# Experts of two MoE layers: plain fp32 products in place of products of two fp32r parts, and weights loaded one stage ahead

## The edit

The rows and the weights are no longer split: one plain fp32 matmul stands where three fp32r ones stood, in both products of both layers. The splits of GpSimd, ScalarE and VectorE go; ScalarE alone copies the transposed rows out of PSUM. The weights of layer 0 are loaded by the queue of SyncE during `route0`, straight to their place. The weights and biases of layer 1 are loaded by the same queue during `project1` (11.5 MB), no longer in `moe`.

```diff
+            def fetch(x):
+                for dst, src in zip((w1, w2), expert_weights(I, 0, x, FF0)):
+                    e.dma_start(dst[:, x], src).then_inc(w_in, 16)
+
             load(0)
             for dst, src in consts:
                 e.dma_start(dst, src).then_inc(loaded, 16)
             load(1)
+            fetch(EXPERTS)
             for i in range(BLOCKS):
+                fetch(i)
...
-            def fetch(x):
-                for raw, src in zip((raw1, raw2), expert_weights(I, 0, x, FF0)):
-                    e.dma_start(raw[:, x % 2], src).then_inc(w_in[x % 2], 16)
-
-            def split(x):
-                e.wait_ge(w_in[x % 2], 32 * (x // 2 + 1))
-                e.tensor_copy(w1[:, HI, x], raw1[:, x % 2])
-                e.tensor_copy(w2[:, HI, x], raw2[:, x % 2]).then_inc(w_hi, 1)
-                e.wait_ge(w_hi, x + 1)
-                e.tensor_tensor(w1[:, LO, x], raw1[:, x % 2], w1[:, HI, x], ALU.subtract)
-                e.tensor_tensor(w2[:, LO, x], raw2[:, x % 2], w2[:, HI, x], ALU.subtract).then_inc(w_lo, 1)
-                if x + 2 < 1 + EXPERTS:
-                    e.wait_ge(w_lo, x + 1)
-                    fetch(x + 2)
-
-            fetch(0)
-            fetch(1)
-            split(0)
             for i in range(BLOCKS):
-                split(i + 1)
...
-        xT = s.sb("xT", [P, 2, 2, CH, P], F32R)
+        xT = s.sb("xT", [P, 2, CH, P])
         sg = s.sb("sg", [P, 2, FF0]) if shared else None
         h = s.sb("h", [P, 2, FC * P])
-        hT = s.sb("hT", [P, 2, 2, FC, P], F32R)
+        hT = s.sb("hT", [P, 2, FC, P])
...
-            if not shared:
-                e.dma_start(b1[:], I["b1"].rearrange("x f -> (x f)").partition_broadcast(P)).then_inc(bias_in, 16)
-                e.dma_start(b2[:], I["b2"].rearrange("x f -> (x f)").partition_broadcast(P)).then_inc(bias_in, 16)
...
                 x = chosen["hidden"]
-                if not shared:
-                    e.wait_ge(w_lo, x + 1)
-                    e.sem_inc(passed, 1)
-                e.wait_ge(xhi, n + 1 + 2)
-                e.wait_ge(xlo, n + 1 + 2)
+                e.wait_ge(xT_ok, n + 1 + 2)
                 e.wait_ge(h_ok, n + 1)
-                for i, (px, pw) in enumerate(PRODUCTS):
-                    for c in range(CH):
-                        m = e.matmul(pH[j][:], xT[:, j, px, c, :],
-                                     w1[:, pw, bass.ds(x, 1), c, :].rearrange("p x f -> p (x f)"),
-                                     start=(i == 0 and c == 0), stop=(i == len(PRODUCTS) - 1 and c == CH - 1))
+                for c in range(CH):
+                    m = e.matmul(pH[j][:], xT[:, j, c, :], w1[:, bass.ds(x, 1), c, :].rearrange("p x f -> p (x f)"),
+                                 start=(c == 0), stop=(c == CH - 1))
                 m.then_inc(hid, 1)
...
                 x = chosen["output"]
-                e.wait_ge(hthi, n + 1 + 2)
-                e.wait_ge(htlo, n + 1 + 2)
+                e.wait_ge(hT_ok, n + 1 + 2)
                 e.wait_ge(y_out, n + 1)
                 for f in range(FC):
-                    for i, (ph, pw) in enumerate(PRODUCTS):
-                        m = e.matmul(pY[j][:], hT[:, j, ph, f, :],
-                                     w2[:, pw, bass.ds(x, 1), f, :].rearrange("p x d -> p (x d)"),
-                                     start=(f == 0 and i == 0), stop=(f == FC - 1 and i == len(PRODUCTS) - 1))
+                    m = e.matmul(pY[j][:], hT[:, j, f, :], w2[:, bass.ds(x, 1), f, :].rearrange("p x d -> p (x d)"),
+                                 start=(f == 0), stop=(f == FC - 1))
                 m.then_inc(y_ps, 1)
...
-            def high(_, r, k, phase):
+            def take(_, r, k, phase):
                 n, j = r * RING + k, k % 2
                 e.wait_ge(turned, n + 1 + RING)
                 e.wait_ge(hid, n + 1)
-                e.activation(xT[:, j, HI], pX[j][:], ACT.Copy).then_inc(xhi, 1)
+                e.activation(xT[:, j], pX[j][:], ACT.Copy).then_inc(xT_ok, 1)
...
-            def low(_, r, k, phase):
-                n, j = r * RING + k, k % 2
-                e.wait_ge(xhi, n + 1 + 2)
-                e.tensor_tensor(xT[:, j, LO], pX[j][:], xT[:, j, HI], ALU.subtract).then_inc(xlo, 1)
...
-            def low_hidden(_, r, k, phase):
-                n, j = r * RING + k, k % 2
-                e.wait_ge(hthi, n + 1 + 2)
-                if shared:
-                    e.tensor_tensor(hT[:, j, LO], pT[j][:], hT[:, j, HI], ALU.subtract).then_inc(htlo, 1)
-                else:
-                    e.scalar_tensor_tensor(hT[:, j, LO], pT[j][:], 0.0, hT[:, j, HI], ALU.max,
-                                           ALU.subtract).then_inc(htlo, 1)
...
-def project1(nc, I, scr, ident, G):
+def project1(nc, I, scr, ident, G, w1, w2, b1, b2):
...
+            def fetch(x):
+                for dst, src in zip((w1, w2), expert_weights(I, 1, x, FF1)):
+                    e.dma_start(dst[:, x], src).then_inc(w_in, 16)
+
             load(0)
             for dst, src in consts:
                 e.dma_start(dst, src).then_inc(loaded, 16)
             load(1)
+            for dst, name in ((b1, "b1"), (b2, "b2")):
+                e.dma_start(dst[:].rearrange("p x f -> p (x f)"), I[name].rearrange("x f -> (x f)").partition_broadcast(P)
+                            ).then_inc(w_in, 16)
             for i in range(BLOCKS):
+                fetch(i)
...
         with ExitStack() as weights:
-            w1 = sb(weights, "w1", [P, 2, 1 + EXPERTS, CH, 2 * FF0], F32R)
-            w2 = sb(weights, "w2", [P, 2, 1 + EXPERTS, FF0 // P, DIM], F32R)
+            w1 = sb(weights, "w1", [P, 1 + EXPERTS, CH, 2 * FF0])
+            w2 = sb(weights, "w2", [P, 1 + EXPERTS, FF0 // P, DIM])
             route0(nc, I, scr, ident, G, w1, w2)
-            moe(nc, I, scr, ident, "e0", w1, w2, G, 0)
-        project1(nc, I, scr, ident, G)
+            moe(nc, I, scr, ident, "e0", w1, w2, None, None, G, 0)
         with ExitStack() as weights:
-            w1 = sb(weights, "w1_1", [P, 2, EXPERTS, CH, FF1], F32R)
-            w2 = sb(weights, "w2_1", [P, 2, EXPERTS, FF1 // P, DIM], F32R)
-            moe(nc, I, scr, ident, "e1", w1, w2, G, 1)
+            w1 = sb(weights, "w1_1", [P, EXPERTS, CH, FF1])
+            w2 = sb(weights, "w2_1", [P, EXPERTS, FF1 // P, DIM])
+            b1 = sb(weights, "b1", [P, EXPERTS, FF1])
+            b2 = sb(weights, "b2", [P, EXPERTS, DIM])
+            project1(nc, I, scr, ident, G, w1, w2, b1, b2)
+            moe(nc, I, scr, ident, "e1", w1, w2, b1, b2, G, 1)
```

More of the change, by code:

```diff
@@ L7 @@
 BF16 = mybir.dt.bfloat16
-F32R = mybir.dt.float32r
 U32 = mybir.dt.uint32
@@ L28 @@
 PARTS = 3
-HI, LO = 0, 1
-PRODUCTS = ((HI, HI), (HI, LO), (LO, HI))
 HEADS1, HD1 = 4, 64
@@ L995, in route0 @@
     with Stage(nc, "rt") as s:
-        FC = FF0 // P
         ND = 3
@@ L1007, in route0 @@
         nxT = s.sb("nxT", [P, CH, BLK])
-        raw1 = s.sb("raw1", [P, 2, CH, 2 * FF0])
-        raw2 = s.sb("raw2", [P, 2, FC, DIM])
         slots = Slots(s, G, ND)
@@ L1025, in route0 @@
         dve = s.sem("dve")
-        w_in = [s.sem(f"w_in{j}") for j in range(2)]
-        w_hi, w_lo = s.sem("w_hi"), s.sem("w_lo")
+        w_in = s.sem("w_in")
         b = s.block()
@@ L1065, in _ @@
                     load(i + 2)
+            e.wait_ge(w_in, 32 * (EXPERTS + 1))
             for j in range(2):
@@ L1218, in _, with moe @@
             slots.all_scattered(e)
-def moe(nc, I, scr, ident, name, w1, w2, G, layer):
+def moe(nc, I, scr, ident, name, w1, w2, b1, b2, G, layer):
     shared = layer == 0
@@ L1248, in moe @@
         turned = s.sem("turned")
-        xhi, xlo = s.sem("xhi"), s.sem("xlo")
+        xT_ok = s.sem("xT_ok")
         hid = s.sem("hid")
@@ L1253, in moe @@
         hturned = s.sem("hturned")
-        hthi, htlo = s.sem("hthi"), s.sem("htlo")
+        hT_ok = s.sem("hT_ok")
         y_ps = s.sem("y_ps")
@@ L1257, in moe @@
         stored = [s.sem(f"stored{j}") for j in range(2)]
-        bias_in = s.sem("bias_in")
         dve, gate_in, gate_out = s.sem("dve"), s.sem("gate_in"), s.sem("gate_out")
         passed = s.sem("passed")
-        w_in = [s.sem(f"w_in{j}") for j in range(2)]
-        w_hi, w_lo = s.sem("w_hi"), s.sem("w_lo")
         b = s.block()
@@ L1295, in _ @@
                 e.wait_ge(stored[j], 16 * (NB // 2) + 16)
-        @b.gpsimd
-        def _(e):
-            if shared:
[L1300 to L1315, removed]
-                    e.wait_ge(w_lo, x + 1)
-                    fetch(x + 2)
         @b.tensor
@@ L1339, in turn @@
                 e.wait_ge(x_in[k], 16 * (r + 1))
-                e.wait_ge(xhi, n + 1)
-                e.wait_ge(xlo, n + 1)
+                e.wait_ge(xT_ok, n + 1)
                 for c in range(CH):
@@ L1348, in hidden @@
                 x = chosen["hidden"]
-                if not shared:
-                    e.wait_ge(w_lo, x + 1)
-                    e.sem_inc(passed, 1)
```

(40 more changed lines are left out.)

## The program it belongs to

```python
# layer 0, on xf = rmsnorm(x + attention), 4096 x 256, hidden width 256
rw = softmax(xf @ Wr.T + expert_bias); topw, topi = top_k(rw, 2); topw = softmax(topw)
shared = (silu(xf @ sW1.T) * (xf @ sW3.T)) @ sW2.T
h = silu(einsum('td,efd->etf', xf, eW1)) * einsum('td,efd->etf', xf, eW3)
eo = einsum('etf,edf->etd', h, eW2)
moe_out = shared + einsum('te,etd->td', combine, eo)
# layer 1, on xn = layernorm(x), hidden width 512
for j in range(8):
    h = relu(einsum('bsh,hf->bsf', x, w1[j]) + b1[j])
    y = einsum('bsf,fh->bsh', h, w2[j]) + b2[j]
    out = out + comb[..., j:j + 1] * y
```

## The kernel as it stood

| | us |
|---|---|
| device time, median of 3 | 3942.95 (3940.7 to 3944.44) |
| the profiled execution: its time, its span | 3942.99, 3941.2 |
| PE busy, whole span | 3124.8 (79%) |
| 2900 to 2950, inside `moe` of layer 0: PE, DVE, ACT, POOL busy; clock | 46.41, 18.83, 22.86, 0; 1.00 |
| 3550 to 3600, inside `moe` of layer 1: PE, DVE, ACT, POOL busy; clock | 48.17, 28.39, 12.40, 0; 1.00 |
| 2750 to 2800, inside `route0`: PE, DVE, ACT, POOL busy; clock | 33.03, 28.43, 20.21, 36.58; 0.76 |
| `route0`, the last four split instructions of GpSimd (L1201 to L1205): start of the first, start of the next scatter (L959) | 2816.36, 2821.80 |
| `route0`, a 128x32 compare of VectorE (L901, two instructions) with GpSimd splitting, and without | 1.30, 0.30 |
| `project1`, 3250 to 3300: busy share of the DMA engines | 0.70 |
| `moe` of layer 1: issue of the two bias loads, first instruction that waited for them | 3401.00, 3412.71 |

### Profiler output for the unedited kernel

One profiled execution on the slowest core, in us unless ns is written; L12 is line 12 of the kernel. 1 busy time (PEld: TensorE's weight loads), 2 busy tenths in 40 slices (PEclk: granted clock), 3 DMA queues, 4 the chain that ended last, 5 costly groups with the idle time before them and its releaser, 6 DMA issues. The chain is left out here.

```text
span 3941.2 us, 81715 instructions
## 1 busy us (share of the span) xinstructions
PE 3124.8 (79%) x22944; PEld 2123.5 (54%) x22945; DVE 2963.3 (75%) x5345; ACT 2438.9 (62%) x4282; POOL 2523.9 (64%) x1424
## 2 busy tenths in 40 slices
PE   7838877777788787788888788866499966599899
PEld 4525544455455555455555555545477744488666
DVE  4449999999999999999999999945533346355444
ACT  2338888888888888887888888853244433122211
POOL 1249889889889888988988988856500046610131
PEclk9968888988878879887888888787699977799999
DMA  4561001141001231001231001026322256522342
GB/s 134 175 121 35 21 24 36 38 73 36 20 24 36 42 69 36 20 24 36 46 65 36 21 24 36 20 100 222 120 84 84 83 163 222 200 76 67 101 142 85
DMA packets 250779, 295.53 MB, mean 75 GB/s; under 512 B 30037, under 2 KB 216149, under 8 KB 250133
## 3 DMA queue, kind: packets, MB, share of 16 engines
q1 hardware_dynamic: 216116, 225.02, 20.1%
q0 software_dynamic: 16608, 49.04, 3.7%
q10 hardware_dynamic: 17664, 16.78, 1.3%
HBM read 144.49 MB, written 146.28 MB: 74 GB/s over the span
## 5 line engine op out<-in xcount | busy, mean ns | idle before, releaser
L804 POOL TENSOR_SCALAR at_w<-at_sb,at_m 128x784 f32<-128x784 f32 x512 | 1148.2, 2243 | 247.3 <-DVE at_m L764 218.7
L622 PE MATMUL at_pT<-ident,at_w 128*128 128x128 f32 x5120 | 844.5, 317 | 327.3 <-ACT at_wT L705 295.4
L622 PEld LDWEIGHTS at_pT<-ident,at_w 128*128 128x128 f32 x5120 | 671.0, 161 | 737.7 <-ACT at_wT L705 506.5
L807 POOL TENSOR_TENSOR at_w<-at_w,at_sb 128x784 f32<-128x784 f32 x512 | 949.6, 1855 | 42.7
L685 ACT ACTIVATE at_sb<-at_pS 128x1024 f32<-128x1024 f32 x640 | 670.4, 1048 | 346.4 <-PE at_pS L610 195.5
L705 ACT ACTIVATE at_wT<-at_pT 128x512 f32<-128x512 f32 x1280 | 707.4, 619 | 8.2 <-PE at_pT L622 7.1
L764 DVE MAX8 at_m<-at_cut 128x8 f32<-128x1024 f32 x512 | 628.8, 1228 | 46.5
L741 DVE MAX8 at_m<-at_sb 128x8 f32<-128x1024 f32 x512 | 620.2, 1211 | 49.4 <-ACT at_sb L685 29.9
L695 ACT ACTIVATE at_w<-at_w,at_negm 128x1024 f32<-128x1024 f32 x512 | 596.9, 1166 | 56.8 <-POOL at_w L807 52.2
L759 DVE MATCH_REPLACE8 at_cut<-at_m,at_sb 128x1024 f32<-128x1024 f32 x512 | 618.6, 1208 | 1.9 <-issue 1.8
L612 PE MATMUL at_pS<-at_k,at_q 96*128 96x512 bf16 x1024 | 348.1, 425 | 67.3 <-issue 37.5
(11 more groups left out here) (261 smaller groups left out, 3929.0 us busy)
## 6 DMA issues: line engine op xcount, KB each, us to landing
scr_xs<-at_zero SPq DMA_DIRECT2D x28, 1408.0 KB, 6.1
e_xb<-scr_xs SPq DMA_DIRECT2D x176, 128.0 KB, 2.1
scr_ys<-e_yb SPq DMA_DIRECT2D x176, 128.0 KB, 1.7
at_q<-scr_qP SPq DMA_DIRECT2D x96, 128.0 KB, 5.0
at_k<-scr_kP SPq DMA_DIRECT2D x96, 128.0 KB, 7.6
scr_o<-at_o ACTq DMA_DIRECT2D x64, 128.0 KB, 1.8
rt_o<-scr_o SPq DMA_DIRECT2D x16, 512.0 KB, 6.0
e_raw<-in_e_w POOLq DMA_DIRECT2D x16, 512.0 KB, 5.5
```

What stands on the lines that cost most here:

```text
L622: m = e.transpose(pT[:, j, (c % 4) * P:(c % 4 + 1) * P], w[:, u % R, c * P:(c + 1) * P], ident[:])
L804: e.tensor_scalar(w[:, z, CUT:], sb[:, z, CUT:], m8[:, z, TOPK - 1:TOPK], None, ALU.is_ge).then_inc(pmask, 1)
L807: e.tensor_tensor(w[:, z, CUT:], w[:, z, CUT:], sb[:, z, CUT:], ALU.mult).then_inc(pmask, 1)
```

## Forecast, written ahead of the run

The prediction took TensorE to bound both expert loops: plain fp32 products add 67 us, less 13 for gaps, 13 for biases and 12 for GpSimd's splits, plus 3 for loads, so 32 us slower: 3975 us, range 3948 to 3997.

## Measured

Change in run time: -0.85%.

| | before | after |
|---|---|---|
| device time, median | 3942.94 us (3940.7 to 3944.44, 4 runs) | 3909.29 us (3907.0 to 3911.85, 4 runs) |
| after over before, 95% interval | | 0.9915 [0.9898, 0.9932] |
| span of the profiled execution | 3941.2 us | 3907.6 us |

The account below looks back on a forecast made before the run.

Parts of the forecast that it names:

- Both expert loops are bound by TensorE, and closing gaps gives 13 us back: Expert loops: TensorE busy 46 to 48 of 50 us; fewer instructions and waits close most 0.2 us gaps, 13 us back.
- Plain fp32 is dearer than three fp32r products, by 67 us: Expert loops: hidden product 0.24 us more per block, output product 0.1 (layer 0) or 0.2 (layer 1) more; 67 us.
- The output product of layer 0 takes half of the 1.51 us of layer 1: Layer 0 experts: fp32r output product taken as half of 1.51 us, so plain fp32 at 0.86 costs 0.1 us more.
- VectorE and ScalarE are off the path, so their splits cost nothing: Expert loops: VectorE and ScalarE have half their time free, so removing their splits is off the path.
- The splits of GpSimd gone from the routing of layer 0, 12 us: Layer 0 routing: splits delayed last scatters 5.4 us and slowed VectorE about 1 us in a block; 12 us back.
- The wait of layer 1's first hidden product for the biases, 12.6 us: Start of layer 1 experts: the first hidden product no longer waits for the biases, 12.6 us given back.
- 11.5 MB more in the projections, 3 us: Layer 1 projection stage: 11.5 MB more pass through DMA engines already 0.70 busy in places, 3 us lost.
- The strongest way to the other side: Layer 0 routing ring shortened by 35 us, not 12, and loop gaps closing for 30, not 13; about 3935 us.

## Looking back

### Why the prediction was wrong

The main cause of the measured outcome: before the change it was not TensorE's array that set the pace of the expert loops, but TensorE's instruction stream, with two register loads per block for the expert's number and one address computation for every weight slice that is picked by it. The dearer products filled time in which the array had stood idle. They put 92 us of work on the array, 93 us of its lost time went, and the two loops together came out 0.8 us shorter. With only the second of the three products reading the high weights again, which halves the address computations and leaves every matmul, split and wait, the kernel before went from 3943.8 us (its median in that set of runs) to 3868.2. What stayed was the gain outside the loops: 15.2 us in the routing of layer 0 and 17.2 us at the start of the experts of layer 1, with 3.1 us lost in the projections between; another 3.2 us came ahead of all changed stages and lies within the spread of that part over the runs, 8.3 us.

The change also halved the address computations, from 8 and 12 per block to 4 and 6. What that is worth with plain fp32 products was not measured, as no run has them with the old number. My estimate from the block times (the pitches) is about 12 us, if the stream with its old addresses would hold a block to the same times as before: in layer 0 that is 3.12 us where the array now needs 3.00, and in layer 1 the array's 4.05 already lies above the stream's 3.88.

Point by point:

- *Both expert loops are bound by TensorE, and closing gaps gives 13 us back.* This is the step that failed. The engine was right and the part of it wrong: its stream, not its array, was the limit, so work added to the array was not simply added to the time. I had named fewer instructions in TensorE's queue and gave them a guess in place of a reading; gaps of 0.2 us in 176 blocks would have been 35 us already, of which 13 is not most. The lost time was 0.60 us per block in layer 0 (3.12 against the 2.52 with register loads and addresses gone) and 0.43 in layer 1 (3.88 against 3.45), 62 + 31 = 93 us in all. A busy share of 46 to 48 in 50 us had looked like an array near its limit. But the record of a group of fp32r matmuls is longer than the time to the next group (0.96 us where 0.80 is enough), so a group that starts late by less than that leaves no idle time: of the 0.60 us only about 0.2 were listed as idle.
- *Plain fp32 is dearer than three fp32r products, by 67 us.* Right for each product, 1.72 us for the hidden one and 1.72 or 0.86 for the output one, as forecast, and short by a term. Measured against the block times without register work (2.52 and 3.45 us), plain fp32 at 3.00 and 4.05 costs 104 x 0.48 + 72 x 0.59 = 92 us (0.59 before rounding). The products alone are 67 of it (104 x 0.33 + 72 x 0.46). The rest is the transposes, which the sum had at nothing: from their start to the next product it is 0.14 us in front of an fp32r product and 0.22 in front of a plain one, and 0.35 and 0.44 for the four of layer 1, so about 0.16 us per block or some 29 us in all (the starts are medians, and 67 + 29 comes near the 92). Why they take longer was not tested. The Trainium skill, "FP8 and Floating Point Precision", section "TensorE Precision Notes", has true fp32 as 4 passes through the array. The trace comes near it, if an fp32r matmul is one pass: one of 512 columns took 0.245 us (1.47 / 6) and a plain one 0.86, 3.5 times as long.
- *The output product of layer 0 takes half of the 1.51 us of layer 1.* Wrong: it was read off another loop. In layer 0 it took 1.17 us in the mean up to the next transpose, 1.07 in a common block and up to 1.68 at the turn of the loop. With half the address computations it took 0.85, and with none 0.80, so it was the stream that could not keep six short matmuls fed. The change made it 0.87, so plain fp32 came out shorter there and not 0.1 us longer.
- *VectorE and ScalarE are off the path, so their splits cost nothing.* Right within 0.07 us per block: with three fp32r products and 4 addresses, layer 0 took 2.71 us per block with the splits and their waits and 2.65 without. With VectorE's low parts and TensorE's waits put back on the changed kernel, the block times stayed 3.00 and 4.05 us and the kernel took 3907.15 us (one run).
- *The splits of GpSimd gone from the routing of layer 0, 12 us.* Right in direction and mechanism: 15.2 us shorter, and 13.7 us came back with the split instructions of GpSimd alone put back. The two parts of the forecast, 5.4 us at the last scatters and 1 us in each of 8 blocks, make 13.4 and not 12, and no run takes them apart. The Trainium skill, "SBUF — State Buffer", section "SBUF: two separate sides", has a pair of ports which GpSimd shares with those VectorE instructions that run in a two-port mode or have two inputs from SBUF, and which one instruction holds to its end. The trace agrees in that a compare of VectorE with two inputs, 0.18 to 0.19 us without splits, took up to 1.2 us with them, while one of GpSimd's splits took 2.3 us. A cast with one input was slowed to 1.2 us as well; which mode it ran in and which port it was, no run here tells.
- *The wait of layer 1's first hidden product for the biases, 12.6 us.* Right in size: it followed its transpose 1.66 us later in place of 15.63, 13.97 us less. The biases were not the whole of it. The product also waits for the split weights of expert 0, and the last of those splits ended at 3405.7 us, against 3413.3 for the product. With the biases alone out of the way it would have started some 7.6 us earlier (an estimate from these two times); the rest came with the splits and the loads of weights gone from that place. Another 3.3 us lay ahead of the transpose: the first load of rows took 5.7 us from its issue to the transpose that waited for it, and 2.1 after the change, where it no longer runs beside loads of weights. That was not in the sum and was not tested by itself.
- *11.5 MB more in the projections, 3 us.* Right: 3.1 us between these two kernels. Over all runs the stage took 205.1 to 208.3 us with these loads in it and 203.3 to 204.5 without.
- *The strongest way to the other side* named the right place, gaps in the loops, at 30 us. They were three times that. It also had 35 us in the routing, which gave 15.2.

Not settled: how an address computation comes to cost 0.10 to 0.11 us of mean block time when its record lasts 46 ns, and how much of the stream's time the two register loads per block (0.30 us each by their records) take apart from the addresses. With both gone layer 0 took 2.52 us per block, with both loads and 4 addresses 2.71, with both loads and 8 addresses 3.12. The Trainium skill, "Advanced Engine Details and Errata", section "Sequencer Loop", says that control instructions are executed by the sequencer's own code while further engine instructions may be read and queued. The numbers here fit that: register work is free as long as the array has enough queued (no idle time at 3.00 and 4.05 us with 4 and 6 addresses) and sets the pace once it has not.

### What to carry to other kernels

Before pricing a change of products, add up the starts of a block group by group and compare them with the same groups in a run without register work. Idle time put down to "issue" is a sign that the engine's own stream may set the pace, and a small amount of it can stand for a large loss: here 0.2 us listed and 0.60 lost. Where the stream does set the pace, more work on the array first fills the time in which it stood idle, and a dynamic address costs nearly what a matmul of 256 columns costs (0.10 to 0.11 us against 0.13). Half the number of distinct slices addressed by a register was worth 75.6 us on the kernel before, more than twice the whole change, with the array's work untouched; that kernel left the low part of the weights out, so it measures the cost and is no gain to be had as it stands. And a time taken in one loop is not good for the other: six matmuls do not take half of twelve when they share a block with the same register loads.

### What the hardware showed that I had not expected

- 4 address computations of 46 ns each, more or less in a block of 12 matmuls and 4 transposes, moved the mean block time by 0.41 and 0.44 us.
- Three fp32r products are well ahead of one plain fp32 product when the stream keeps up: 2.65 against 3.00 us per block in layer 0, 3.44 against 4.05 in layer 1, and 3825.09 against 3909.29 us for the kernel (on unsplit operands, so without the low parts).
- Where the array was kept busy, the same two transposes took 0.14 us to the start of an fp32r product and 0.22 to the start of a plain fp32 one.
- fp32r matmuls of 256 columns with a weight load each started every 0.13 us (twelve in 1.51 us) and those of 512 columns every 0.25 us (six in 1.46 to 1.49); and with the register work removed twelve still took 1.52 and six of 512 columns 1.46; only the six of 256 columns in layer 0 became faster, 0.80 us in place of 1.07 to 1.68.
